# Row maxima of an attention stage moved within SBUF, and the opening of a delta-rule stage in another order

### What is the reference?

```python
# stage 1: gated delta rule, 16 key heads, 2 value heads each, head size 128
qkv = causal depthwise convolution (4 taps) of (LN(x) @ W_qkv.T)
kk  = kk / max(norm(kk), 1e-12)
beta, decay = sigmoid(LN(x) @ W_b.T), exp(-softplus(LN(x) @ W_a.T + dt_bias) * exp(A_log))
for t: delta = (v - k.S) * beta;  S = S * decay + k (x) delta;  o = q.S
x  += (rmsnorm(o) * silu(z)) @ W_out.T
# stage 2: cross attention over channels, 16 heads of size 16, 512 x 512 scores per head
dot  = einsum('bhdt,bhds->bhts', q, k) / 4
dot  = mask * dot - (1 - mask) * 1e6
x   += softmax(dot) * mask @ v
# stage 3: gated feed-forward, with a Walsh-Hadamard transform of the hidden units
x  += fwht(silu(h @ W1.T) * (h @ W3.T)) @ W2.T
```

### What does the change do?

In the attention stage the DRAM tensor and the separate read are gone: each group's high and low rows go by two DMA transfers, issued in one step, from an 8-partition tile in SBUF straight into their row of the query stack. The tiles of high and low rows become two each. So that a group fills one contiguous stretch of a row, the stacks hold the even heads first and then the odd ones. In the delta stage the prologues put the first weights ahead of the gate columns, the decay scans ahead of the convolutions on VectorE, the key's norm between the value convolutions, and the rest of the weight splits last, on VectorE in level 3 of the first section; the wait for the level tiles moves to where the levels begin.

```diff
         def pe_prologue(pe):
             first = Section(0, 0)
             for j in range(GATE):
+                if j == VALUE + 1:
+                    pe_norms(pe, first)
                 for half in range(2):
                     pe_project(pe, first, 0, j, 0, None, half)
-            pe_norms(pe, first)
             E["kss"].wait(pe, first, 0)
             for i in range(4):
                 pe_kq(pe, first, i)
...
         def act_prologue(act):
             first = Section(0, 0)
+            for j in range(RING):
+                act_weights(act, 0, j)
             act.wait_ge(pads, 5)
             for q in range(NM):
                 act_beta(act, first, q)
-            for j in range(RING):
-                act_weights(act, 0, j)
-            for j in range(GATE):
-                act_conv(act, first, j)
+            act_conv(act, first, KEY)
+            act_conv(act, first, QUERY)
+            act_square(act, first, None)
+            act_conv(act, first, VALUE)
+            act_norms(act, first)
+            act_conv(act, first, VALUE + 1)
             for j in range(RING, PIECES):
                 act_weights(act, 0, j)
-            act_square(act, first, None)
-            act_norms(act, first)
...
+            if not prev:
+                dve.wait_ge(ones_set, 2 * (LEVELS - 1))
             for lv in range(1, LEVELS):
+                if lv == 3 and not prev:
+                    for j in range(RING, PIECES):
+                        dve_weights(dve, 0, j)
...
         def dve_prologue(dve):
             first = Section(0, 0)
-            dve.wait_ge(pads, 4)
-            dve.wait_ge(ones_set, 2 * (LEVELS - 1))
+            dve_beta(dve, first, 0, 0)
             dve_conv_weights(dve, first, 0)
-            dve_beta(dve, first, 0, 0)
             for j in range(RING):
                 dve_weights(dve, 0, j)
-            for j in range(GATE):
-                dve_conv(dve, first, j)
-            for j in range(RING, PIECES):
-                dve_weights(dve, 0, j)
-            dve_norm_guard(dve, first)
-            dve_normed(dve, first)
+            dve.wait_ge(pads, 4)
             for q in range(NM):
                 dve_decays(dve, first, q)
+            dve_conv(dve, first, KEY)
+            dve_conv(dve, first, QUERY)
+            dve_norm_guard(dve, first)
+            dve_conv(dve, first, VALUE)
+            dve_normed(dve, first)
+            dve_conv(dve, first, VALUE + 1)
...
-        mxh = m.sb("neg_max_hi", [8, P], F32R)
-        mxl = m.sb("neg_max_lo", [8, P], F32R)
+        mxh = [m.sb(f"neg_max_hi{i}", [8, P], F32R) for i in range(2)]
+        mxl = [m.sb(f"neg_max_lo{i}", [8, P], F32R) for i in range(2)]
...
-                        sp.dma_start(dst[r * XD:(r + 1) * XD, e:HH:2, :].bitcast(F32),
+                        sp.dma_start(dst[r * XD:(r + 1) * XD, QD * e:QD * (e + 1), :].bitcast(F32),
...
-            h, tt = 2 * (n % 16 // 4) + n // 16, n % 4
+            h, tt = n // 4, n % 4
...
-                E["mr0"].wait(pe, u, n + 15)
-                E["mr1"].wait(pe, u, n + 15)
+                E["mr0"].wait(pe, u, 2 * n + 31)
+                E["mr1"].wait(pe, u, 2 * n + 31)
...
-            h, st = 2 * (n % 4) + n // 16, n % 16 // 4
+            h, st = QD * (n // 16) + n % 4, n % 16 // 4
...
         def act_max(act, u, g):
             E["mt"].wait(act, u, g)
-            if g == 0:
-                E["mw"].wait_before(act, u)
+            if g < 2:
+                E[f"mr{g}"].wait_before(act, u)
             else:
-                E["mw"].wait(act, u, 32 * g - 1)
-            act.activation(mxh[:, :], turn[0:8, 0:P], ACT.Copy, scale=-1.0).then_inc(E["mxh"].sem, 1)
-
-        def act_max_out(act, u, g):
+                E[f"mr{g - 2}"].wait(act, u, 31)
+            act.activation(mxh[g % 2][:, :], turn[0:8, 0:P], ACT.Copy, scale=-1.0).then_inc(E["mxh"].sem, 1)
+
+        def act_max_rows(act, u, f, g):
 
             E["mxh"].wait(act, u, g)
             E["mxl"].wait(act, u, g)
-            if g >= 2:
-                E[f"mr{g % 2}"].wait(act, u, 15)
-            else:
-                E[f"mr{g % 2}"].wait_before(act, u)
             for i, part in enumerate((mxh, mxl)):
-                act.dma_start(max_d[g % 2, i], part[:, :].bitcast(F32)).then_inc(E["mw"].sem, 16)
-
-        def act_max_in(act, u, f, g):
-
-            E["mw"].wait(act, u, 32 * g + 31)
-            h0 = 4 * (g % 2) + g // 2
-            act.dma_start(qs[f][R_MAX:R_MAX + 2, h0:h0 + 3:2, :].bitcast(F32),
-                          max_d[g % 2].rearrange("o (h q) t -> o h (q t)", h=2)).then_inc(E[f"mr{g % 2}"].sem, 16)
+                act.dma_start(qs[f][R_MAX + i:R_MAX + i + 1, 2 * g:2 * g + 2, :].bitcast(F32)
+                              .rearrange("r h (q t) -> r (h q) t", t=P), part[g % 2][:, :].bitcast(F32))\
+                    .then_inc(E[f"mr{g % 2}"].sem, 16)
...
-                if n == 4:
-                    act_max_in(act, u, f, 2)
-                elif n == 3:
+                if n == 3:
                     act_max(act, u, 3)
                 elif n == 5:
-                    act_max_out(act, u, 3)
-                elif n == 12:
-                    act_max_in(act, u, f, 3)
+                    act_max_rows(act, u, f, 3)
                 elif n in (11, 19, 27) and has1:
                     act_max(act, u + 1, n // 8 - 1)
                 elif n in (13, 21, 29) and has1:
-                    act_max_out(act, u + 1, n // 8 - 1)
-                elif n in (20, 28) and has1:
-                    act_max_in(act, u + 1, 1 - f, n // 8 - 2)
+                    act_max_rows(act, u + 1, 1 - f, n // 8 - 1)
```

More of the change, by code:

```diff
@@ L1173, in cross_attention @@
         parts_d = nc.dram_tensor("qk_parts", [2, 2, 2, P, HID], F32).ap()
-        max_d = nc.dram_tensor("row_maxima", [2, 2, 8, P], F32).ap()
         s2 = [m.ps(f"s2_{i}") for i in range(2)]
@@ L1181, in cross_attention @@
             pq=1, pk=1, pv=1, full=2, hi=2, lo=2, vsb=1, vz=2, st0=16 * 10, st1=16 * 10,
-            s1=STEPS, rm=STEPS, mt=4, mxh=4, mxl=4, mr0=32, mr1=32, mw=128, sw=64, s2=STEPS, ex=STEPS,
+            s1=STEPS, rm=STEPS, mt=4, mxh=4, mxl=4, mr0=64, mr1=64, sw=64, s2=STEPS, ex=STEPS,
             av=SETS, oc=2, dt=1, rc=1, rt=1, rx=1, mix=3, o=1, x=1, hw0=16, hw1=16, hp=1, hc=1, hb=8, hhi=1, hlo=1, hst=32).items()}
@@ L1247, in stack_masks @@
                 for side, dst in ((0, qs[f]), (1, ks[f])):
-                    sp.dma_start(dst[R_MASK:R_MASK + 4, e:HH:2, :].bitcast(F32),
+                    sp.dma_start(dst[R_MASK:R_MASK + 4, QD * e:QD * (e + 1), :].bitcast(F32),
                                  mst[:, side, :].bitcast(F32).unsqueeze(1).to_broadcast([4, QD, HID]))\
@@ L1523, in act_start @@
                 act_max(act, 0, g)
-                act_max_out(act, 0, g)
-                if g < 2:
-                    act_max_in(act, 0, 0, g)
+                act_max_rows(act, 0, 0, g)
         def act_unit(act, u, b, f, has1, has2):
@@ L1610, in dve_max_rest @@
             E["mxh"].wait(dve, u, g)
-            dve.scalar_tensor_tensor(out=mxl[:, :], in0=turn[0:8, 0:P], scalar=-1.0, in1=mxh[:, :].bitcast(F32),
+            dve.scalar_tensor_tensor(out=mxl[g % 2][:, :], in0=turn[0:8, 0:P], scalar=-1.0, in1=mxh[g % 2][:, :].bitcast(F32),
                                      op0=ALU.mult, op1=ALU.subtract).then_inc(E["mxl"].sem, 1)
```

### Where does the old version spend its time?

One profiled execution on the slowest core, in us unless ns is written; L12 is line 12 of the kernel. 1 busy time (PEld: TensorE's weight loads), 2 busy tenths in 40 slices (PEclk: granted clock), 3 DMA queues, 4 the chain that ended last, 5 costly groups with the idle time before them and its releaser, 6 DMA issues. The chain is left out here.

```text
span 4247.9 us, 69123 instructions
## 1 busy us (share of the span) xinstructions
PE 3922.7 (92%) x26288; PEld 2918.6 (69%) x26288; DVE 2951.4 (69%) x5022; ACT 2426.1 (57%) x4813; POOL 638.1 (15%) x585
## 2 busy tenths in 40 slices
PE   3899999999999999999999999995798989699998
PEld 2677777777777777777777777773444444488886
DVE  3788888888888888888888888874555556322222
ACT  2677777777777767777776777662444445311111
POOL 0000000000000000000000000002356555310110
PEclk7999999999999999999999999997899999899999
DMA  2010111010100101011000111003656574310001
GB/s 77 16 43 26 33 36 33 26 34 25 38 31 26 43 16 43 26 33 36 29 30 30 29 36 33 26 16 64 108 97 112 101 118 86 94 33 8 21 16 40
DMA packets 156674, 188.05 MB, mean 44 GB/s; under 512 B 13340, under 2 KB 97052, under 8 KB 156348
## 3 DMA queue, kind: packets, MB, share of 16 engines
q1 hardware_dynamic: 153916, 182.62, 18.1%
q10 hardware_dynamic: 2432, 1.05, 0.2%
HBM read 151.31 MB, written 30.15 MB: 43 GB/s over the span
## 5 line engine op out<-in xcount | busy, mean ns | idle before, releaser
L406 PE MATMUL pj<-xh,w_hi 128*128 128x512 f32 x1536 | 684.5, 446 | 16.8 <-DVE w_lo L745 16.6
L406 PE MATMUL pj<-xh,w_lo 128*128 128x512 f32 x1536 | 607.5, 396 | 0.0
L406 PE MATMUL pj<-xl,w_hi 128*128 128x512 f32 x1536 | 600.9, 391 | 0.0
L1054 POOL TENSOR_TENSOR silu_z<-silu_z,exp_z 128x512 f32<-128x512 f32 x128 | 191.8, 1521 | 2602.7 <-ACT exp_z L632 2602.7
L1607 DVE TENSOR_REDUCE row_max<-s 128x1 f32<-128x512 f32 x512 | 341.0, 686 | 277.3 <-PE s L1353 274.2
L1539 ACT ACTIVATE probs<-s 128x512 f32<-128x512 f32 x512 | 293.5, 594 | 319.6 <-PE s L1377 315.5
L406 PEld LDWEIGHTS pj<-xh,w_hi 128*128 128x128 f32 x1536 | 291.2, 190 | 65.5 <-DVE w_lo L745 17.0
L406 PEld LDWEIGHTS pj<-xh,w_lo 128*128 128x128 f32 x1536 | 288.9, 188 | 66.2
L406 PEld LDWEIGHTS pj<-xl,w_hi 128*128 128x128 f32 x1536 | 292.3, 190 | 50.0 <-issue 14.8
L1377 PE MATMUL s<-q_stack,k_stack 128*128 128x512 f32 x512 | 252.3, 495 | 72.0 <-DMA q_stack<-row_maxima 66.2
L811 DVE SCALAR_TENSOR_TENSOR conv_v<-conv_in,conv_w_section,conv_v 128x512 f32<-128x512 f32 x384 | 287.9, 750 | 10.7 <-ACT conv_v L615 1.6
(11 more groups left out here) (257 smaller groups left out, 9937.7 us busy)
## 6 DMA issues: line engine op xcount, KB each, us to landing
w_raw<-in_w_in SPq DMA_DIRECT2D x128, 256.0 KB, 6.4
decays<-decay_by_head SPq DMA_DIRECT2D x64, 512.0 KB, 3.7
decays<-decay_by_head SPq DMA_DIRECT2D x64, 256.0 KB, 5.5
q_stack<-qk_parts SPq DMA_DIRECT2D x128, 128.0 KB
k_stack<-qk_parts SPq DMA_DIRECT2D x128, 128.0 KB
f_raw<-in_f_w SPq DMA_DIRECT2D x32, 256.0 KB, 2.7
x_all<-in_x SPq DMA_DIRECT2D x4, 1024.0 KB, 10.8
source<-in_ctx SPq DMA_DIRECT2D x8, 512.0 KB
```

The costliest lines, as they stand in the source:

```text
L406: mm = pe.matmul(pj[j % 2][:, :], a[:, j, k * P:(k + 1) * P], b[:, k, bp * WIN:(bp + 1) * WIN], start=(n == 0), stop=(n == 3 * KT - 1))
L1054: pool.tensor_tensor(sz[p][:, :], sz[p][:, :], ez[p][:, :], ALU.mult).then_inc(E["sz"].sem, 1)
```

### How long did it take before?

| | |
|---|---|
| time, median of 3 runs | 4244.57 us (4244.35 to 4247.62) |
| profiled execution: time, span | 4249.73 us, 4247.9 us |
| TensorE busy, whole span | 3922.7 us (92%) |
| VectorE, ScalarE, GpSimd busy | 2951.4 (69%), 2426.1 (57%), 638.1 (15%) us |
| attention stage, 2990 to 3645 us: TensorE busy, granted clock | 587.92 us of 655, 0.94 |
| within one unit, 3206 to 3240.2 us: TensorE busy, granted clock | 33.85 us of 34.20, 0.99 |
| 3240.2 to 3245.5 us: TensorE busy, DMA share | 0.18 us of 5.30, 1.03 |
| 3245.5 to 3252 us: TensorE busy, granted clock | 6.45 us of 6.50, 0.56 |
| opening, 98 to 127 us: TensorE, VectorE busy, granted clock | 19.77 and 20.85 us of 29.00, 0.78 |
| section after it, 127 to 300 us: TensorE busy, granted clock | 166.85 us of 173, 0.98 |

### What did the forecast say?

TensorE was taken to bound both changed places, by waits for row maxima in attention and a late start in the delta stage's opening. Total 78 + 12 = 90 us, giving 4155 us, range 4135 to 4195.

### What happened to the run time?

New time over old: 0.9783, so faster.

| | before | after |
|---|---|---|
| time, median | 4245.27 us (4244.35 to 4247.62) | 4154.41 us (4151.91 to 4156.68) |
| ratio, 95% interval | | 0.9783 (0.9768 to 0.9798) |
| span of the profiled execution | 4247.9 us | 4154.9 us |

The change made the kernel 91 us faster (2.2%). The medians are of four runs each.

The account below looks back on a forecast made before the run.

Parts of the forecast that it names:

- The main cause, waits for row maxima: Attention stage, second score pass: the 66.2 us in 15 waits for row maxima at unit starts mostly go.
- Read back in a later step of ScalarE's program: Attention, one unit start: maxima written at 3231.23 were read back only at 3237.59; TensorE stood still for 5.17 us.
- The flight of 8 us among the stack loads: Attention, unit start: sent at about 3231.3, the group lands near 3239.3, about when the first score wants it (3240.4).
- The clock: Attention: eight long waits drop the granted clock to 0.56 for some 6.5 us, costing about 2.9 us each.
- What stays behind: Attention: of a bound of 89 us, 78 counted, leaving about 0.7 us a start for landings late in full DMA queues.
- The opening: Delta stage's opening: 6 us from weights first, about 6 us from scans and norm chain under the projections; 12 us.
- decay scans and norm chain moved under the projections: Delta stage's opening: scans (3.51 us) and norm chain run under the projections instead of behind them, about 6 us.
- where VectorE has room: Delta stage: splits of 2.6 us move into the first section, where VectorE was said to have room.
- Slower, by transfers that land over 13 us after issue: Attention: eight-row transfers land late and hold back both stacks' loads, each start waits 2 us longer; 4265 us, chance 0.02.

### Why was the prediction right, and where its terms were off?

The prediction was 4155 us (4135 to 4195), from 78 us in the attention stage and 12 us in the delta stage's opening. Measured were 4154.4 us, and by the two traces 82 and 11 us. The main cause was named rightly; that the smaller terms add up as they do is partly luck.

**The main cause, waits for row maxima: right.** Before the change, TensorE's second score pass stood still at the start of 15 units until the maxima of the unit's second group had landed, 66.2 us in all. Afterwards it waited 2.9 us. The cause is that a group's last transfer is issued one landing earlier. The old path was write, landing, read, landing. In a unit of the old kernel the write went out at 3231.23, the read at 3237.59, and the score that waited for it started at 3245.55. Two runs bound the cause from both sides. With direct transfers within SBUF that were issued only in the old read's step, 62.8 us of the waits were back and the kernel took 4230.65 us, beside 4234.74 us with the new opening and the old attention stage. So neither the path through SBUF alone nor the new order of heads is the gain. With the DRAM path kept and its read placed four steps sooner, the kernel before went from 4250.10 to 4229.58 us: waits for maxima fell to 14.0 us, but ScalarE now stood 95.1 us waiting for the writes, and TensorE 49.9 us for ScalarE's exponentials (4.5 before). With the attention stage's change alone the kernel took 4167.63 us, 82 us less than the kernel before on that chip.

**"Read back in a later step of ScalarE's program": half of it.** The prediction named the read's late step as what held it back. A read four steps sooner, with the write to DRAM kept, gave 20 of the 82 us. The other part was the write's own landing: in the run with the early read it was 6.4 us from the write's issue to the read's. The prediction's sum did not suffer, as it let the group go at the time of the old write.

**The flight of 8 us among the stack loads: right.** The prediction kept the old read's 8 us for the new transfer. With direct transfers issued late, it was 8.0 us from issue (3213.42) to the waiting score (3221.46), with a DMA share of 1.06; the old read took 8.0 us (3237.59 to 3245.55) with 1.05. In the changed kernel a score at a unit's start comes 9.3 us after the issue, and does not wait. The Trainium skill (DMA: Bandwidth & Descriptors, Latency and other measured facts) puts most of a small transfer's fixed cost down to the receipt from the memory it writes, with HBM the slowest target. The old read and the new transfer both write SBUF, and the traces agree that they take the same time. They do not bear out the order of the memories: a write to DRAM landed within 6.4 us of its issue (DMA share 1.07), sooner than the 8.0 us into SBUF, though at another moment of the stack loads. The same page (Issuing engines are not separate DMA queues) says that transfers run on the same 16 DMA engines and interleave, whichever engine issued them; this fits the 8.0 us of a 4 KB transfer from ScalarE's queue beside the stack loads from SyncE's.

**The clock: right in kind, too small, as the short pauses counted too.** The prediction took 2.9 us for each of eight long pauses, 23 us, and nothing for the seven short ones. TensorE's busy time in the stage fell by 28.7 us (587.9 to 559.2), and its granted clock went from 0.94 to 1.00. The rows around a pause of 2.52 us in the kernel before (window, length, TensorE's busy time, then the other engines, the granted clock, DMA share and GB/s) show what was left out:

```profile
3200.00:3206.00 6.00, 3.66 (x15) 1.57 (x16) 1.95 (x4) 1.30 (x3) 4.53 (x5) 0.79 0.37 115
3206.00:3212.00 6.00, 5.81 (x33) 3.53 (x32) 3.27 (x6) 2.77 (x6) 2.03 (x3) 0.93 1.06 127
```

The pause ended at 3202.34; from 3204.5 to 3206.5 the granted clock was 0.50, the lower of the two levels. Over the 12 us behind such a pause it was 0.85 or 0.86 in five cases (pauses of 2.5 to 3.2 us), and 0.74 behind one of 3.3 us; behind the shortest, 1.98 us, it was 1.00. From these rows an estimate: five times 1.5 us (the same 182 matmuls took 37.4 to 37.7 us, and 36.0 behind the 1.98 us pause), once 3.1 us (6.5 us at 0.52), and 18.6 us for seven long pauses (6.5 us each at 0.55 to 0.65) make 29 us, about the 28.7 measured. The eighth long pause, 9.3 us ahead of the second pass's first score, gave nothing back: the clock behind it was 0.76 before and is 0.79 now. The Trainium skill (TensorE: Matmul & The Clock Gate, Part 1) says that the throttled state is the default and activity lifts it; the rows agree, as the same matmul took 0.77 us behind a 5.17 us pause and 0.47 without one.

**What stays behind: right in size, wrong in cause.** The prediction kept back about 11 us for maxima that land late. Late landings cost 2.9 us. But TensorE's waits for exponentials grew from 4.5 to 14.9 us, which the prediction did not foresee. That its 11 us are near what stayed behind, 2.9 + 10.4, is luck. A transfer within SBUF takes ScalarE 0.63 us to issue, two in one step 1.3 us, and in a timeline of the changed kernel the exponential that TensorE wanted started only after such a pair. With the pair spread over two steps the wait fell to 10.8 us, where three traces with the pair in one step show 14.5 to 15.8. So the pairing is about 4 of these 10 us, and 6 have no shown cause. The stage's terms by the traces: 63.3 us fewer waits for maxima, plus 28.7 of clock, less 10.4 for exponentials, is 81.6 us; the starts of the scores give 92.9 - 11.3 = 81.6 us.

**The opening: right in sum, off in its parts.** The prediction had TensorE start 6 us sooner and took 6 us more from decay scans and norm chain moved under the projections. TensorE started 8.5 us sooner (90.39 for 98.89), and the first section 13.4 us sooner, so that 4.9 are left for the second part. What the scans' place is worth of it is open: with only the scans put back behind the convolutions the section started at 114.3 us, against 113.1 in the changed kernel and 110.9 to 111.4 in three other traces with the scans first. VectorE has the same work in either order and is busy 21.3 of the 27 us between 86 and 113 us. What it lost before was idle time: 16.11 us before its first instruction, which are 7.8 us now, and 5.06 us at the first convolution:

```profile
105.70 2.33 DVE L811 SCALAR_TENSOR_TENSOR conv_k<-conv_in,conv_w_section,conv_k 128x512 f32<-128x512 f32 x3 [5.06 <-ACT conv_k L615]
```

The prediction also took it that the splits moved into the first section would cost nothing, "where VectorE has room". That step failed, though at a small price. The section takes 44.8 us instead of 42.2, and 1.1 of these 2.6 us are the splits' doing. Timeline of the kernel after, level 3 of that section:

```profile
126.44 1.29 DVE L746 TENSOR_TENSOR w_lo<-w_raw,w_hi 128x512 fp32r<-128x512 f32 x2
...
127.65 1.28 DVE L746 TENSOR_TENSOR wo_lo<-w_raw,wo_hi 128x512 fp32r<-128x512 f32 x2
128.85 0.74 DVE L933 TENSOR_TENSOR x_l<-xp,half_mask 128x256 f16<-128x256 f32 x2
...
129.32 0.29 PE L496 MATMUL tp<-x_l,t_and_u 128*128 128x64 f16 x4 [1.08 <-DVE x_l L933]
```

VectorE finishes the four splits before it gives the level its tile, so TensorE waits 1.08 us. The rest goes with the clock: TensorE had stood 2.69 us before the section, and from 113 to 157.8 us its granted clock was 0.89 and its busy time 40.4 us, where they had been 0.92 and 38.7 us in the same work before. With the new opening alone, TensorE was busy 38.7 us in that section at 0.92, which took 43.3 us, and the second section started 14.0 us sooner than in the kernel before. So the opening is worth 11 us in one trace and 14 in another, and the clock in and before the first section is part of the difference. An average load of 69% does not say that an engine has room at a given step.

**Slower, by transfers that land over 13 us after issue:** this did not come. TensorE's second pass never waited more than 2.0 us for maxima.

### What carries over to other kernels?

Data that go through DRAM pay for two landings, and in this kernel each took 6 to 8 us while the DMA share was above 1.0 (how long they take without the other loads was not measured); look for the time of the last issue, not for the bytes or the memory. Before moving a wait's issue earlier, ask what the issuing engine would have to wait for: ScalarE's early read only moved the pause from TensorE's queue into its own. And a pause on TensorE is worth more than its length where the granted clock falls behind it: here 63 us fewer of these waits came with 28.7 us less busy time for the same matmuls, and pauses of only 2.5 us were among those that the lower clock followed.

### What did the runs show of the hardware that was not expected?

Issuing is not free for the engine that computes, and its price depends on the transfer's form: on ScalarE's queue the write of 8 rows of 512 B to DRAM took 0.27 to 0.32 us, the read of two rows into the stack 0.60 us, and the transfer of 8 partitions into one row of one partition 0.63 us. The changed kernel moves fewer bytes in fewer transfers (two a group instead of three) and yet takes 1.3 us of ScalarE in one step, where it had been 0.6 at most.
